# Softmax reciprocals of an attention kernel: spread by a VectorE copy and turned by two transposes instead of four fp32 matmuls

## Chip, cores and metric

One core of a Trainium2 chip runs the whole program. The metric is the device time of one execution in microseconds (us). Engine names in the rows: PE is TensorE (PEld its weight loads), DVE is VectorE, ACT is ScalarE, POOL is GpSimd, SP is SyncE.

## What is computed

The input has 8 images of 32x32 positions and 768 channels. Per image: a group norm, projections to q, k and v, a rotation of q and k, attention of 12 heads of 64 channels over 1024 positions with an added mask, a 5x5 depthwise convolution of v ("lepe"), an output projection and a residual.

```python
q = x @ wq.T + bq
k = (x @ wk.T + bk) * scaling
v = x @ wv.T + bv
lepe = conv_general_dilated(v, lepe_w, feature_group_count=C) + lepe_b   # 5x5
qk = einsum('bnld,bnmd->bnlm', theta_shift(qh, sin, cos), theta_shift(kh, sin, cos)) + mask
attn = softmax(qk, axis=-1)
out = swapaxes(einsum('bnlm,bnmd->bnld', attn, vr), 1, 2).reshape(B, H, W, -1) + lepe
return x + (out @ wo.T + bo)
```

## The kernel before

Each engine has a program of its own, written out by hand; semaphores order them. After a short preparation (weights split into two fp16 parts) every engine runs `steps`: for each of 8 images a **first** step, four **middle** steps (a hardware loop) and a **last** step, then `after(b)`, the output projection of the image. That makes 48 steps. A step t handles two heads, which lie on the 128 partitions as two halves of 64 channels; while it attends, TensorE also computes the q, k, v projections of step t + 1 in pieces (`project`, L704, `SHARE` says how many matmuls go where).

Inside a step the work is cut into slots i. Slots 0 to 15 each make one 128x1024 block of scores: `scores(i)` on TensorE (L739, into PSUM tile `ps`), the mask addition and row minimum on VectorE (L914, called min(i) here; the score is negated), the exponential on ScalarE (L643, into `prob`, with the row sums into column i of `rowsum`). Two slots later TensorE turns the block with eight 128x128 transposes (L747, into `pt`) and ScalarE copies it out (L610, `p_turned`). Four blocks (two heads by two times 128 queries) make a group g = 0 to 3 of 256 queries. `values(g, ...)` multiplies them by v (L757) into `pv[:, 0, :]`, 128 partitions (two heads by 64 channels) by 256 queries, in the slots 6, 7, 8 for g = 0, 10 to 12 for g = 1, 14 to 16 for g = 2, and all at once in slot 18 for g = 3.

The attended values have to be divided by the row sums. These lie with queries on the partitions, and are wanted with queries along the free dimension. So VectorE's `inverse(g)` takes the reciprocals of four columns (L887, `rowrec`, at the start of slots 5, 9, 13, 17), and behind the last matmul of `values(g)` TensorE multiplies each column, broadcast to 64 wide, by the identity (L765): four fp32 matmuls with 64 columns of weights and 128 moving columns, which the trace records as eight. They fill `pv[:, 1, :]`:

```python
pe.wait_ge(s_rec, t * NG + (g + 1))
for u in range(2):
    for h in range(2):
        at = NG * g + 2 * u + h
        mm = nc.tensor.matmul(pv[h * HD:(h + 1) * HD, 1, u * P:(u + 1) * P],
                              rowrec[:, at:at + 1].to_broadcast([P, HD]), ident[:],
                              start=True, stop=True)
mm.then_inc(s_pv, 1)
```

ScalarE's `inverse_out(g)` copies `pv[:, 1, :]` into the SBUF tile `inv_sb` (L615), and VectorE's `attended(g)` multiplies (L891), in slots 9, 13, 17 and 19 (`INVERSE_AT`). Behind the last L765 of a step TensorE goes on with `turn_values` (L716, transposes of the next v) and the scores of the next step.

The convolution's 25 taps are shared: ScalarE makes products (L624, `tap`) that GpSimd adds up (L544, `dw_all`, 14 additions a step); VectorE does 11 taps by itself (L877 and L880, `dw`), which GpSimd's last addition of a step takes in. VectorE also rotates q and k (L836, L841, L845; GpSimd's share is L516), computes statistics of the next image in slot 17 of all but the last step (L141: two records in a middle step, four in a first one), copies half of the turned v (L850), and starts each step with a copy of 30 columns of constants from SBUF to SBUF (L905, `dw_cols`). SyncE issues the loads, among them one of the mask for each slot.

Of the kernel before, what the change touches and what calls it, by code (L numbers as in the profile page):

```python
# [22 lines left out]
HD = C // NH  # L23
P = 128
# [3 lines left out]
NQ = 2 * NK  # L28
# [7 lines left out]
LAG = 2  # L36
NG = 4
# [10 lines left out]
FREE = 1  # L48
# [271 lines left out]
def main(nc, g, xt, mask, gavg_in, out, w_scr):  # L320
    fp32, fp16 = FP32, FP16
    cols, sin_sb, cos_sb, sign, ident = g.cols, g.sin_sb, g.cos_sb, g.sign, g.ident
    wo_sb, xn, kq, kq_swap, v_sb, pj, s_const = g.wo_sb, g.xn, g.kq, g.kq_swap, g.v_sb, g.pj, g.s_const
    with ExitStack() as ctx:
        def sb(name, shape, dt):
            return ctx.enter_context(nc.sbuf_tensor(name, shape, dt))

        def pb(name, shape, dt):
            return ctx.enter_context(nc.psum_tensor(name, shape, dt))

        def sem(name):
            return ctx.enter_context(nc.semaphore(name))
# [16 lines left out]
        rowrec = sb("rowrec", [P, NQ], fp32)  # L349
        prob = sb("prob", [P, NPROB, L], fp32)  # L350
        p_turned = sb("p_turned", [P, 2, 2, NK, GQ], fp32)
        inv_sb = sb("inv_sb", [P, GQ], fp32)
# [13 lines left out]
        pv = pb("pv", [P, 2, GQ], fp32)  # L366
# [24 lines left out]
        s_ev = sem("s_ev")  # L391
        s_pv = sem("s_pv")
        s_rec = sem("s_rec")
        s_inv = sem("s_inv")
        s_att = sem("s_att")
        s_dw = sem("s_dw")
# [295 lines left out]
        def _(pe):  # L692
# [33 lines left out]
            def step(t, b, j, jn, first, last):  # L726
# [24 lines left out]
                def values(g, k_first, k_stop):  # L751
                    if k_first == 0:
                        pe.wait_ge(s_ev, t * NQ + NG * (g + 1) + FREE)
                        pe.wait_ge(s_att, t * NG + g + FREE)
                    for k in range(k_first, k_stop):
                        for h in range(2):
                            nc.tensor.matmul(pv[h * HD:(h + 1) * HD, 0, :], v_nat[:, k, h, :],  # L757
                                             p_turned[:, g % 2, h, k, :], start=(k == 0), stop=(k == NK - 1))
                    if k_stop < NK:
                        return  # L760
                    pe.wait_ge(s_rec, t * NG + (g + 1))
                    for u in range(2):
                        for h in range(2):
                            at = NG * g + 2 * u + h
                            mm = nc.tensor.matmul(pv[h * HD:(h + 1) * HD, 1, u * P:(u + 1) * P],  # L765
                                                  rowrec[:, at:at + 1].to_broadcast([P, HD]), ident[:],
                                                  start=True, stop=True)
                    mm.then_inc(s_pv, 1)

                late = LATE if last else 0  # L770
# [51 lines left out]
        def _(dve):  # L822
# [11 lines left out]
            def rotate_cos(p, n):  # L834
                dve.wait_ge(s_swap[n], p * 32 + 32)
                nc.vector.tensor_tensor(kq[:, n, :], kq[:, n, :], cos_sb[:], ALU.mult).then_inc(s_rcos, 1)  # L836
# [22 lines left out]
            def step(t, b, j, jn, first, last):  # L859
# [25 lines left out]
                def inverse(g):  # L885
                    dve.wait_ge(s_exp, t * NQ + NG * (g + 1) + FREE)
                    nc.vector.reciprocal(rowrec[:, NG * g:NG * g + NG], rowsum[:, NG * g:NG * g + NG]).then_inc(s_rec, 1)  # L887

                def attended(g):
                    dve.wait_ge(s_inv, t * NG + (g + 1))  # L890
                    nc.vector.tensor_tensor(attended_of(j)[:, g * GQ:(g + 1) * GQ], pv[:, 0, :], inv_sb[:],  # L891
                                            ALU.mult).then_inc(s_att, 1)
# [13 lines left out]
                for i in range(NQ + 5):  # L906
# [17 lines left out]
                    if last:  # L924
                        if i == 0:
                            g.aggregate(dve, b + 1)
                        if i == 1:
                            g.deviations(dve, b + 1)
                        for c in {5: (0,), 6: (1, 2), 7: (3, 4), 8: (5,)}.get(i, ()):
                            g.low(dve, b + 1, c)  # L930
                        taps({2: 1, 3: 1, 4: 1, 9: 2, 10: 1, 11: 1, 12: 1, 13: 1, 14: 1, 15: 1}.get(i, 0))
                    else:
                        taps({2: 1, 3: 1, 4: 1, 5: 1, 6: 1, 9: 1, 13: 1, 15: 1, 16: 2, 17: 1}.get(i, 0))
                        if i == 17:
                            dve.wait_ge(s_xs[0], b * 16 * (NT - 1) + j * 16 + 16)
                            if first:
                                dve.wait_ge(g.small, (b + 1) * g.SMALL + FREE)
                            g.stats(dve, j, x_res[:].rearrange("p a n -> p (a n)"))
                            if first:
                                dve.wait_ge(s_xs[1], b * 16 + 16)  # L940
                                g.stats(dve, NT - 1, out_sb[:].rearrange("p a n -> p (a n)"))
                    for n in range(1 if last else 2):
                        if i == (16 if last else 7 + 4 * n):
                            rotate_cos(t + 1, n)
                        if i == (17 if last else 8 + 4 * n):
                            rotate_sum(t + 1, n)
                        if i == (19 if last else 10 + 4 * n):
                            rotated_low(t + 1, n)
# [10 lines left out]
            def after(b):  # L959
                for a in range(2 * NT):  # L960
# [4 lines left out]
                                            ALU.add).then_inc(s_res, 1)  # L965

            steps(dve, step, after)


# [35 lines left out]
```

## Time and profile before

| | |
|---|---|
| median of 3 runs | 4108.62 us (4104.38 to 4114.01) |
| the profiled execution: its own time | 4106.67 us |
| the profiled execution: its span | 4105.0 us |
| granted TensorE clock, mean | 0.983 of full speed |
| busy: PE, DVE, ACT, POOL | 95%, 77%, 72%, 57% |
| a middle step | 71.1 us |

The profile comes from one execution. Its span is that of the instructions; its own time adds 1.67 us around them. "Idle before us <-" at a row is time in which the engine had nothing to do before it, and what ended that. On TensorE the ends of matmuls are modelled and overlap, so a start-to-start distance, or the chain's merged durations, says more than the mean of one record.

### The profile page before, as it was taken

The numbers are of one execution on the slowest core, as the hardware profiler recorded it, in microseconds if no ns is written. First come the engines' busy times: TensorE is split into PE (matmuls) and PEld (weight loads), VectorE is DVE, ScalarE is ACT, GpSimd is POOL, SyncE is SP. The second block draws the span as 40 slices with busy tenths as digits, with TensorE's granted clock in tenths as the row PEclk, the third lists the DMA queues.
The fourth block names the chain that finished last, engine by engine and source line by source line (L and its number), as shares of the span: only waits on it lengthen the run. The fifth ranks groups of instructions, "written<-read, shape, count | busy, mean of one in ns | idle before, by whom it ended". The sixth has DMA issues, their size and how long they took to land.

```text
span 4105.0 us, 75237 instructions
## 1 busy us (share of the span) xinstructions
PE 3901.3 (95%) x24632; PEld 2266.3 (55%) x24632; DVE 3161.7 (77%) x3300; ACT 2958.1 (72%) x3947; POOL 2320.9 (57%) x972
## 2 busy tenths in 40 slices
PE   3999999999999999999999999999999999999998
PEld 1555545555455554555555564555555555455554
DVE  4788848888488884988758886688857888488883
ACT  3787848888487874888757876688756878478783
POOL 2565636666365663666645655466644666456563
PEclk9999999999999999999999999999999999999999
DMA  7655545555455545555455554555635555455553
GB/s 272 195 173 188 183 138 192 170 179 191 148 177 184 178 159 179 171 179 178 160 178 188 178 188 139 176 180 178 205 121 187 182 169 201 134 183 173 189 181 111
DMA packets 223008, 721.89 MB, mean 176 GB/s; under 512 B 31168, under 2 KB 31424, under 8 KB 218560
## 3 DMA queue, kind: packets, MB, share of 16 engines
q1 hardware_dynamic: 213952, 684.41, 51.1%
q0 software_dynamic: 8832, 34.61, 2.1%
q8 instruction: 127, 2.08, 0.2%
q14 instruction: 97, 0.79, 0.1%
HBM read 555.84 MB, written 34.60 MB: 144 GB/s over the span
## 4 chain that ended last, share of the span: by engine, by line
PE 65%; issue 13%; ACT 7%; POOL 5%; DVE 5%; SPq 2%; DMA 2%; DVEq 1%; ACTq 0%; POOLq 0%
PE pj L704 20%; PE pv L757 11%; PE ps L739 11%; PE pt L747 10%; PE ps L813 9%; POOL dw_all L544 4%; DVE ps L914 2%; ACT prob L643 2%; DMA mask_sb<-mask_in 2%; ACT p_turned L610 2%; ACT tap L624 1%; SPq L438 1%; PE pv L765 1%; PE pj L161 1%; DVE dw L880 1%
## 5 line engine op out<-in xcount | busy, mean ns | idle before, releaser
L544 POOL TENSOR_TENSOR dw_all<-dw_all,tap 128x1024 f32<-128x1024 f32 x576 | 1519.5, 2638 | 774.6 <-ACT tap L624 752.7
L704 PE MATMUL pj<-xraw,w_sb 128*128 128x512 f16 x5292 | 1277.1, 381 | 63.9 <-DMA w_sb<-w_scr 40.4
L914 DVE CUSTOM_DVE_ANT_0 ps<-ps,mask_sb 128x1024 f32<-128x1024 f32 x768 | 941.2, 1226 | 395.2 <-PE ps L739 290.0
L880 DVE SCALAR_TENSOR_TENSOR dw<-v_pad,dw_cols,dw 128x1024 f32<-128x1024 f32 x480 | 1082.2, 2254 | 3.1
L643 ACT ACTIVATE prob<-ps,neg_max 128x1024 f32<-128x1024 f32 x768 | 856.1, 1115 | 204.6 <-DVE neg_max L914 195.5
L610 ACT ACTIVATE p_turned<-pt 128x1024 f32<-128x1024 f32 x768 | 787.1, 1025 | 272.9 <-PE pt L747 272.2
L704 PEld LDWEIGHTS pj<-xraw,w_sb 128*128 128x128 f16 x5292 | 486.4, 98 | 658.9 <-issue 154.2
L747 PE MATMUL pt<-ident,prob 128*128 128x128 f32 x6144 | 813.9, 276 | 20.8 <-ACT p_turned L610 20.8
L747 PEld LDWEIGHTS pt<-ident,prob 128*128 128x128 f32 x6144 | 721.8, 143 | 200.3 <-issue 83.6
L624 ACT ACTIVATE tap<-v_pad,dw_cols 128x1024 f32<-128x1024 f32 x672 | 788.2, 1174 | 22.2 <-POOL dw_all L544 21.2
L757 PE MATMUL pv<-p_turned,v_nat 128*64 128x256 f32 x6144 | 776.7, 390 | 28.6 <-ACT p_turned L610 28.6
L757 PEld LDWEIGHTS pv<-p_turned,v_nat 128*64 128x64 f32 x6144 | 405.3, 137 | 277.3 <-issue 77.8
L739 PE MATMUL ps<-k_hihi,q_stack 128*128 128x512 f16 x1536 | 468.0, 387 | 39.4 <-issue 19.8
L739 PE MATMUL ps<-k_lolo,q_stack 128*128 128x512 f16 x1536 | 466.5, 386 | 0.0
L813 PE MATMUL ps<-o_split,wo_sb 128*128 128x512 f16 x1728 | 374.3, 379 | 0.0
L516 POOL TENSOR_TENSOR kq_swap<-kq_swap,sin_sb 128x1024 f32<-128x1024 f32 x98 | 323.6, 3302 | 45.4 <-DMA kq_swap<-kq 45.4
L526 POOL TENSOR_TENSOR o_split<-dw_all,o_split 128x1024 f32 (+1 forms) x40 | 85.2, 2129 | 398.5 <-ACT o_split L631 398.5
L813 PEld LDWEIGHTS ps<-o_split,wo_sb 128*128 128x128 f16 x1728 | 169.1, 98 | 202.1
L964 DVE TENSOR_TENSOR out_sb<-out_sb,x_res 128x512 f32<-128x512 f32 x96 | 66.5, 693 | 273.6 <-ACT out_sb L685 273.6
L845 DVE TENSOR_TENSOR kq_lo<-kq,kq_hi 128x1024 f16<-128x1024 f32 x98 | 259.5, 2648 | 13.4 <-ACT kq_hi L582 13.4
L554 POOL DMA_DIRECT2D out_t<-out_sb x96 | 52.5, 547 | 379.1 <-DVE out_sb L964 357.5
L739 PEld LDWEIGHTS ps<-k_hihi,q_stack 128*128 128x128 f16 x1536 | 146.1, 100 | 217.9 <-issue 49.0
(70 smaller groups left out, 2823.9 us busy)
## 6 DMA issues: line engine op xcount, KB each, us to landing
mask_sb<-mask_in SPq DMA_DIRECT2D x768, 512.0 KB, 3.3
kq_swap<-kq SPq DMA_DIRECT2D x196, 256.0 KB, 2.4
w_sb<-w_scr SPq DMA_DIRECT2D x50, 768.0 KB, 4.5
xraw<-xt_in SPq DMA_DIRECT2D x18, 1536.0 KB, 8.3
k_hihi<-kq_hi SPq DMA_DIRECT2D x196, 128.0 KB, 2.3
k_lolo<-kq_lo SPq DMA_DIRECT2D x196, 128.0 KB, 2.4
x_res<-xt_in SPq DMA_DIRECT2D x96, 256.0 KB, 2.9
out_t<-out_sb POOLq DMA_DIRECT2D x96, 256.0 KB, 3.0
```

Of the source, the lines that this page charges most:

```text
L516: nc.gpsimd.tensor_tensor(kq_swap[:, n, :], kq_swap[:, n, :], sin_sb[:], ALU.mult).then_inc(s_rsin, 1)
L544: nc.gpsimd.tensor_tensor(dw_all[:], tap[:, 0] if k == 1 else dw_all[:], dw[:] if k == DW_AT else tap[:, n % 2], ALU.add).then_inc(s_add, 1)
L610: nc.scalar.activation(p_turned[:, i // NG % 2, i % 2, :, i // 2 % 2 * P:(i // 2 % 2 + 1) * P], pt[:].rearrange("p a (k q) -> p (a k) q", ...
L624: nc.scalar.activation(tap[:, k % 2].rearrange("p (r c) -> p r c", c=SIDE), v_pad[:, r:r + SIDE, c:c + SIDE], ACT.Identity, scale=dw_cols[ ...
L643: nc.scalar.activation(prob[:, i % NPROB, :], ps[:, i % 2].rearrange("p a n -> p (a n)"), ACT.Exp, scale=-1.0, bias=neg_max[:, i:i + 1], a ...
L704: mm = nc.tensor.matmul(pj[:], w_sb[:, n, k, s, :], xn[:, k, m, h * HALF:(h + 1) * HALF], start=(y == 0), stop=(y == PER - 1))
L739: mm = nc.tensor.matmul(ps[:, i % 2, n, :], q_stack[:, h, q * P:(q + 1) * P], k_part[:, h, n * HALF:(n + 1) * HALF], start=(s == 0), stop= ...
L747: mm = nc.tensor.transpose(pt[:, k // 4, k % 4 * P:(k % 4 + 1) * P], prob[:, i % NPROB, k * P:(k + 1) * P], ident[:])
L757: nc.tensor.matmul(pv[h * HD:(h + 1) * HD, 0, :], v_nat[:, k, h, :], p_turned[:, g % 2, h, k, :], start=(k == 0), stop=(k == NK - 1))
L813: mm = nc.tensor.matmul(ps[:, m % 2, h, :], wo_sb[:, k, s, m * P:(m + 1) * P], o_split[:, k, r, h * HALF:(h + 1) * HALF], start=(k == 0 an ...
L880: ins = nc.vector.scalar_tensor_tensor(image, src, dw_cols[:, w:w + 1], image, ALU.mult, ALU.add)
L914: nc.vector.tensor_tensor_reduce(out=ps[:, i % 2].rearrange("p a n -> p (a n)"), in0=ps[:, i % 2].rearrange("p a n -> p (a n)"), in1=mask_ ...
```

## The change

`widened(g)` on VectorE copies the four reciprocals of a group, each repeated 64 times, into `inv_sb` (128x256), at the end of slots 5, 9, 13 and 17: in slot 17 behind everything the slot did before in first and middle steps (attended(2), one tap, the statistics). It waits for its own reciprocal (`s_rec`) and for attended(g - 1), which read `inv_sb` (`s_att`). TensorE waits for the new semaphore `s_wide` instead of `s_rec`, and transposes the two 128x128 halves of `inv_sb` into `pv[:, 1, :]` in place of the four matmuls. What follows stays: ScalarE copies `pv[:, 1, :]` back into `inv_sb`, VectorE multiplies.

```diff
--- before.py
+++ after.py
@@ -391,6 +391,7 @@
         s_ev = sem("s_ev")
         s_pv = sem("s_pv")
         s_rec = sem("s_rec")
+        s_wide = sem("s_wide")
         s_inv = sem("s_inv")
         s_att = sem("s_att")
         s_dw = sem("s_dw")
@@ -758,13 +759,9 @@
                                              p_turned[:, g % 2, h, k, :], start=(k == 0), stop=(k == NK - 1))
                     if k_stop < NK:
                         return
-                    pe.wait_ge(s_rec, t * NG + (g + 1))
+                    pe.wait_ge(s_wide, t * NG + (g + 1))
                     for u in range(2):
-                        for h in range(2):
-                            at = NG * g + 2 * u + h
-                            mm = nc.tensor.matmul(pv[h * HD:(h + 1) * HD, 1, u * P:(u + 1) * P],
-                                                  rowrec[:, at:at + 1].to_broadcast([P, HD]), ident[:],
-                                                  start=True, stop=True)
+                        mm = nc.tensor.transpose(pv[:, 1, u * P:(u + 1) * P], inv_sb[:, u * P:(u + 1) * P], ident[:])
                     mm.then_inc(s_pv, 1)
 
                 late = LATE if last else 0
@@ -885,6 +882,13 @@
                 def inverse(g):
                     dve.wait_ge(s_exp, t * NQ + NG * (g + 1) + FREE)
                     nc.vector.reciprocal(rowrec[:, NG * g:NG * g + NG], rowsum[:, NG * g:NG * g + NG]).then_inc(s_rec, 1)
+
+                def widened(g):
+                    dve.wait_ge(s_rec, t * NG + (g + 1))
+                    dve.wait_ge(s_att, t * NG + g + FREE)
+                    nc.vector.tensor_copy(inv_sb[:].rearrange("p (i c) -> p i c", c=HD),
+                                          rowrec[:, NG * g:NG * g + NG].unsqueeze(2).to_broadcast([P, NG, HD])
+                                          ).then_inc(s_wide, 1)
 
                 def attended(g):
                     dve.wait_ge(s_inv, t * NG + (g + 1))
@@ -939,6 +943,8 @@
                             if first:
                                 dve.wait_ge(s_xs[1], b * 16 + 16)
                                 g.stats(dve, NT - 1, out_sb[:].rearrange("p a n -> p (a n)"))
+                    if i >= LAG + 3 and (i - LAG - 3) % NG == 0 and i < NQ + 2:
+                        widened((i - LAG - 3) // NG)
                     for n in range(1 if last else 2):
                         if i == (16 if last else 7 + 4 * n):
                             rotate_cos(t + 1, n)
```

In the new file the lines behind `s_wide` stand one lower or, behind the removed matmuls, three higher: L765 becomes L764, L880 becomes L877, L887 becomes L884, L891 becomes L895; the copy is L889.

The end of a middle step on VectorE, before:

```order
L887 RECIPROCAL rowrec<-rowsum 128x4
L891 TENSOR_TENSOR o_split<-pv,inv_sb 128x256
L879 REGISTER_ALU
L880 SCALAR_TENSOR_TENSOR dw<-v_pad,dw_cols,dw 128x1024
L935 ISA
L141 ISA
L141 BN_STATS bn<-x_res 128x6
L141 ISA
L141 BN_STATS bn<-x_res 128x6
L890 REGISTER_ALU
L891 ISA
L891 TENSOR_TENSOR o_split<-pv,inv_sb 128x256
```

and with the change:

```order
L895 TENSOR_TENSOR o_split<-pv,inv_sb 128x256
L876 REGISTER_ALU
L877 SCALAR_TENSOR_TENSOR dw<-v_pad,dw_cols,dw 128x1024
L939 ISA
L141 ISA
L141 BN_STATS bn<-x_res 128x6
L141 ISA
L141 BN_STATS bn<-x_res 128x6
L887 REGISTER_ALU
L889 COPY inv_sb<-rowrec 128x256
L895 ISA
L895 TENSOR_TENSOR o_split<-pv,inv_sb 128x256
```

(BN_STATS is L141's statistics; `o_split<-pv,inv_sb` is `attended`, first of g = 2, at the end of g = 3.) The copy stands between the statistics and attended(3); the reciprocal of g = 3 stands five operations ahead of it, as before.

TensorE at the same place (values(3), the turning of the reciprocals, `turn_values` of the next step), before:

```order
L704 MATMUL pj<-xraw,w_sb 128x512 x4
L754 REGISTER_ALU
L757 MATMUL pv<-p_turned,v_nat 64x256 x16
L765 MATMUL pv<-ident,rowrec 64x128 x4
L714 ISA
L716 MATMUL ps<-ident,v_sb 128x128 x4
L712 REGISTER_ALU
```

and with the change:

```order
L705 MATMUL pj<-xraw,w_sb 128x512 x4
L755 REGISTER_ALU
L758 MATMUL pv<-p_turned,v_nat 64x256 x16
L764 MATMUL pv<-ident,inv_sb 128x128 x2
L715 ISA
L717 MATMUL ps<-ident,v_sb 128x128 x4
L713 REGISTER_ALU
```

Two transposes that read `inv_sb` stand where four matmuls that read `rowrec` stood; the transposes of the next v follow as before.

## Rows read from the trace of the kernel before

**Rows 1.** The page: section 1 (busy time), section 4 (chain that ended last).
```profile
PE 3901.3 (95%) x24632; PEld 2266.3 (55%) x24632; DVE 3161.7 (77%) x3300; ACT 2958.1 (72%) x3947; POOL 2320.9 (57%) x972
...
PE 65%; issue 13%; ACT 7%; POOL 5%; DVE 5%; SPq 2%; DMA 2%; DVEq 1%; ACTq 0%; POOLq 0%
```

**Rows 2.** Middle step in stretches: us; busy PE, PEld, DVE, ACT, POOL; clock, DMA, GB/s.
```profile
1182.56:1226.70 44.14, 44.14 (x282) 25.81 (x283) 38.87 (x37) 38.34 (x51) 31.50 (x12) 1.00 0.56 197
...
1246.00:1253.70 7.70, 7.51 (x41) 3.78 (x39) 6.21 (x9) 5.55 (x10) 2.27 (x1) 1.00 0.35 112
```

**Rows 3.** The chain of waits, middle step: start us, us, engine, tile, line.
```profile
1207.63 0.44 PE pv L765 x8
...
1210.33 0.87 PE pt L747 x8
...
1237.70 0.91 ACT p_turned L610
1238.61 1.07 ACT tap L624
...
1239.95 0.94 ACT p_turned L610
...
1241.01 3.67 PE pv L757 x32
1244.68 0.44 PE pv L765 x8
```

**Rows 4.** Timeline of PE, first projection of the next step that waits for ScalarE.
```profile
1253.68 2.12 PE L704 MATMUL pj<-xraw,w_sb 128*128 128x512 f16 x9 [0.19 <-ACT kq L576]
```

**Rows 5.** Timeline of DVE, end of the middle step.
```profile
1228.41 3.11 DVE L880 SCALAR_TENSOR_TENSOR dw<-v_pad,dw_cols,dw 128x1024 f32<-128x1024 f32 x1
...
1232.58 2.67 DVE L845 TENSOR_TENSOR kq_lo<-kq,kq_hi 128x1024 f16<-128x1024 f32 x1
...
1243.47 1.27 DVE L141 BATCH_NORM_STATS2 bn<-x_res 128x512 f32 x2
...
1246.96 1.35 DVE L905 COPY dw_cols<-cols 128x30 f32 x1
```

**Rows 6.** Timeline of POOL in the same stretch.
```profile
1231.81 2.37 POOL L544 TENSOR_TENSOR dw_all<-dw_all,tap 128x1024 f32<-128x1024 f32 x1 [1.38 <-ACT tap L624]
1239.75 6.01 POOL L544 TENSOR_TENSOR dw_all<-dw_all,tap 128x1024 f32<-128x1024 f32 x2 [5.58 <-ACT tap L624]
1245.91 2.36 POOL L544 TENSOR_TENSOR dw_all<-dw_all,dw 128x1024 f32<-128x1024 f32 x1
```

**Rows 7.** L905, L829 by line (ns min/median/max, first and last start); L891 by form.
```profile
L905 DVE COPY dw_cols<-cols x48: 173/1348/1368, 102.0 to 3952.5; 128x30 f32 x32, 128x30 f32<-128x30 f32 x16
...
L829 DVE TENSOR_SCALAR sin_sb<-sin_sb,sign x1: 748/748/748, 65.9 to 65.9; 128x1024 f32<-128x1024 f32 x1
...
L891 DVE TENSOR_TENSOR o_split<-pv,inv_sb 128x256 f32<-128x256 f32 x64 | 26.6, 416 | 85.6 <-ACT inv_sb L615 85.6
```

**Rows 8.** End of a first step: timelines of DVE, POOL and PE.
```profile
1173.54 1.26 DVE L141 BATCH_NORM_STATS2 bn<-out_sb 128x6 f32<-128x512 f32 x2
...
1174.79 2.36 POOL L544 TENSOR_TENSOR dw_all<-dw_all,dw 128x1024 f32<-128x1024 f32 x1
...
1169.88 3.67 PE L757 MATMUL pv<-p_turned,v_nat 128*64 128x256 f32 x32 [0.33 <-ACT p_turned L610]
```

**Rows 9.** A last step: timelines of POOL, ACT and PE.
```profile
1005.64 3.09 POOL L544 TENSOR_TENSOR dw_all<-dw_all,tap 128x1024 f32<-128x1024 f32 x1 [1.53 <-ACT tap L624]
...
1021.63 5.69 POOL L544 TENSOR_TENSOR dw_all<-dw_all,tap 128x1024 f32<-128x1024 f32 x2 [0.99 <-ACT tap L624]
...
1033.95 1.17 ACT L624 ACTIVATE tap<-v_pad,dw_cols 128x1024 f32<-128x1024 f32 x1 [2.63 <-POOL dw_all L544]
...
1036.44 3.67 PE L757 MATMUL pv<-p_turned,v_nat 128*64 128x256 f32 x32 [1.93 <-ACT p_turned L610]
```

**Rows 10.** The page: section 5, the transposes of the probabilities.
```profile
L747 PE MATMUL pt<-ident,prob 128*128 128x128 f32 x6144 | 813.9, 276 | 20.8 <-ACT p_turned L610 20.8
```

## Prediction

> **What bounds the kernel now.** The page comes first: TensorE is busy for 95% of the span, and the chain that ended last runs through it for 65% [rows 1]. A mean over unlike stretches doesn't price an edit, so the second view is the busy time by stretch of a middle step. In its longest stretch, from the first projection to the scores of slot 13, TensorE is busy for 44.14 of 44.14 us at the full granted clock [rows 2]: a matmul taken out there shortens the step. The third view is the chain of waits at the end of the step [rows 3]. There TensorE waits for ScalarE (p_turned, tap, inv_sb, p_turned, back to back), then does values(3) in 3.67 us and the reciprocals in 0.44, to 1245.12. From there it runs on into the next step with 0.19 us of idle before the projection at 1253.68 [rows 2, 4]. So the last group's reciprocals are on the path as well. The fourth view, VectorE's and GpSimd's timelines side by side [rows 5, 6], shows what the new copy meets.
>
> **What TensorE saves.** L765 takes 0.44 us a group, and eight transposes of the same shape and type as the new ones take 0.87, so 0.109 each [rows 3]: two take 0.22, and a group saves 0.22.
> - g = 0 and 1 lie in the full stretch: 0.44 us a step.
> - g = 2 saves nothing. Behind it TensorE waits for ScalarE, whose p_turned ends at 1238.61 and again at 1240.89 [rows 3]; that cover would only go if ScalarE were earlier.
> - g = 3 saves 0.22, but the wait for the copy is counted against it below.
>
> **What the copy costs by itself.** No row shows a copy of 256 columns from SBUF to SBUF. From below the 30-column copy at its shortest, 0.173 us; from above the 256-column multiplication, 0.416; a single-input operation of 1024 columns takes 0.748 [rows 7]. Between 0.173 and 0.748 a column costs 0.58 ns, so I take 0.173 + 226 x 0.58 ns = 0.30.
>
> **What the copy waits for.** The 30-column copy L905 takes 1.35 us as a rule [rows 7]. In the middle step it starts at 1246.96 and ends at 1248.31; GpSimd's last addition runs from 1245.91 to 1248.27 [rows 5, 6]. An SBUF-to-SBUF copy on VectorE thus waits until the GpSimd operation under way has ended, and is done 0.04 us behind it; with 226 more columns 0.17 behind it. The Trainium skill, page SBUF — State Buffer, section Who interferes with whom, has this as an exclusive lock on a port pair that a copy in a two-port mode shares with GpSimd. The trace agrees for L905 and doesn't show a source that repeats each element; by this rule the new copy would wait too.
>
> **Copies of g = 0, 1, 2, middle and first steps: nothing.** For g = 2 the tap before it ends at 1231.52, 0.29 us before the next addition starts (1231.81), and an operation later kq_lo (1232.58, 2.67 us) has to sit out that addition to 1234.18 anyway and ends at 1235.25, about 1.07 behind it [rows 5, 6]. A min that is 0.3 us later is taken in by that wait. The other two have the same pattern. Without it each would cost up to 0.30.
>
> **The copy of g = 3, 32 middle steps.** The statistics before it end at 1244.74 (the next instruction can start 0.08 earlier). GpSimd's pair of additions holds until 1239.75 + 6.01 = 1245.76 [rows 5, 6]. The copy is done at 1245.93; a release reaches TensorE 0.12 later (1240.89 to 1241.01 in the chain [rows 3]); two transposes, 0.22: 1246.27 instead of 1245.12, so 1.15 late. Queued behind this wait on TensorE are the transposes of v, scores(0) and the first projections; the 0.19 of idle takes in some [rows 4]. Late: 0.96. Net 0.96 - 0.44 = +0.52 a step, 32 x 0.52 = **+16.6**.
>
> **Eight first steps.** Two more statistics end at 1174.80, so the copy can start at 1174.72; GpSimd's last addition starts at 1174.79 [rows 8]. Those 0.07 us decide. I take the copy as first: done at 1175.02, transposes done at 1175.36, where L765 ended at 1169.88 + 3.67 + 0.44 = 1173.99: 1.37 late, less 0.19 and 0.44, +0.74, times 8 = **+5.9**.
>
> **Eight last steps.** The copies of g = 1 and 2 fall where an addition has just begun (1005.64, 1021.63), and wait some 2.2 us each [rows 9], and min(10) and min(14) behind them. That delays ScalarE's exponentials and taps; but GpSimd, freed of a VectorE tap in between, can be earlier. TensorE has 1.93 us of idle before values(3), set by a tap that waited 2.63 for GpSimd [rows 9], so its own saving is lost, and the copy of g = 3, which in a last step follows attended(2) at once, has the 3.67 us of values(3) to hide in. I bound this between -0.5 (additions earlier) and +1.5 (taps later), take +0.5: **+4**.
>
> **Sum.** 16.6 + 5.9 + 4 = +26.5. The profiled execution took 4106.67 us, so 4133.2; the median of the runs is 1.95 above that execution, and on its footing it is **4135**. About 0.2% (8 us) is what a measurement of this kernel can tell from no change.
>
> **Rivals**, all on that footing.
> - *A, GpSimd gets ahead in the first steps.* The copy then waits until 1177.15, the transposes end at 1177.66, 3.67 late, net +3.04 and +24.3 in eight: 4153. For it: the last instruction is only done at 1174.80, a hair behind 1174.79. Against: instructions start 0.08 before that.
> - *B, the broadcast source keeps the copy off the shared port.* It costs 0.42 at most and waits for nobody. Middle steps: done at 1245.08, transposes at 1245.42, +0.30 - 0.19 - 0.44 = -0.33, 32 times -10.6; first steps +0.86, +6.9; last 0: 4105. For it: no row has such a source. Against: L905 is the same operation between the same memories.
> - *C, faster: the step's start hides the wait.* The next step opens on VectorE with L905, which is held until 1248.3 whatever TensorE does [rows 5]. If that, the mask's landing and ScalarE set TensorE's pace there, the 1.15 cost nothing and 40 x 0.44 = 17.6 remain: 4091. It decides once that path has over a microsecond to spare against TensorE's. Against: only 0.19 of idle [rows 2, 4].
> - *D, two transposes alone don't overlap.* One transpose's record lasts 276 ns [rows 10]; two in line would be 0.55, so a group costs 0.33 more than in my sum, three groups of 40 steps +40: 4175. Against: eight go in 0.87. The Trainium skill, page TensorE: Matmul & The Clock Gate, Part 4, gives about 275 ns for one in a kernel and says that such transposes don't release the clock gate; by that figure the edit loses on TensorE itself. The trace agrees with it for the record, not for the distance, and has the full clock through stretches with transposes.
>
> **How the numbers follow.** My case 0.42 and A 0.25 (the 0.07 us lean to the copy, no more), D 0.03: slower by over 0.2%, 0.70. B 0.17: within 0.2%. C 0.13: faster. The range 4100 to 4160 takes in B, my case and A with the bounds of the last steps, and leaves out C and D, 0.16.
>
> **What would show it.** Right: transposes of one group 0.22 us in the chain; the copy's median above 0.3 us, in middle steps ending about 0.17 behind GpSimd's addition before last; a wait of TensorE for L889 in 40 steps, about 1.3 us each; a middle step of 71.6 us instead of 71.1. The copy at 0.3 to 0.4 everywhere would be B; TensorE idle before 1253.68's counterpart much as before, with a late L764, would be against me, and a middle step of 70.7 C. A wait of 3.6 us in first steps is A. A later min(14) in middle steps would show that its cover was worth less than I say.

## The result, and the profile after

The changed kernel takes 4100.47 us in the median of 22 runs, the one before 4107.32 (also 22): a ratio of 0.998 with a 95% interval of 0.9974 to 0.9987. It is faster by 6.9 us in the medians and some 8 by the ratio, where 26 us slower (4135) was forecast: at the very foot of the forecast's range, and just at its bound of 0.2%. The profiled execution has a span of 4099.4 us against 4105.0.

The page of the changed kernel, sections 1 and 4:

```profile
span 4099.4 us, 73317 instructions
...
PE 3857.3 (94%) x23480; PEld 2208.8 (54%) x23480; DVE 3198.3 (78%) x3492; ACT 2959.2 (72%) x3947; POOL 2334.1 (57%) x972
...
PE 68%; issue 13%; DVE 7%; POOL 5%; ACT 5%; DMA 1%; DVEq 0%; POOLq 0%; ACTq 0%; SPq 0%
```

TensorE has lost 44 us of busy time and VectorE gained 37 [rows 1]. The sum that the forecast made is over kinds of steps, so the first reading is how long each kind takes. A step's interval runs from its first scores record to that of the next step, and the table has the mean over the 8 images (7 for the last step, with the output projection in it). For one middle step that reads as follows on TensorE, before:

```profile
1245.98 0.59 PE L739 MATMUL ps<-k_hihi,q_stack 128*128 128x512 f16 x2
...
1317.10 0.59 PE L739 MATMUL ps<-k_hihi,q_stack 128*128 128x512 f16 x2
```

(71.12 us), and after:

```profile
1247.44 0.38 PE L740 MATMUL ps<-k_hihi,q_stack 128*128 128x512 f16 x1
...
1318.97 0.59 PE L740 MATMUL ps<-k_hihi,q_stack 128*128 128x512 f16 x2
```

(71.53).

| interval, us | before | after | a step | steps | together | forecast |
|---|---|---|---|---|---|---|
| first step | 72.00 | 72.75 | +0.75 | 8 | +6.0 | +5.9 |
| middle step | 71.12 | 71.54 | +0.42 | 32 | +13.4 | +16.6 |
| last step, output projection | 141.98 | 138.82 | -3.16 | 8 | -25.3 | +4 |

The sum is -5.9, the spans differ by -5.6. Forty of 48 steps went nearly as forecast (+19.4 together against +22.5), and the eight last ones gave back more than these lost.

**Where the forecast held.** The copy and the transposes by source line, and the end of a middle step on VectorE, GpSimd and TensorE (start us, duration us):

```profile
L889 DVE COPY inv_sb<-rowrec x192: 268/281/2452, 129.4 to 4023.0; 128x256 f32<-128x256 f32 x192
...
  PE pv L764: 52.8, 40
```

```profile
1243.80 1.27 DVE L141 BATCH_NORM_STATS2 bn<-x_res 128x512 f32 x2
1244.99 1.24 DVE L889 COPY inv_sb<-rowrec 128x256 f32<-128x256 f32 x1
...
1248.42 0.22 DVE L909 COPY dw_cols<-cols 128x30 f32 x1
...
1242.94 3.15 POOL L545 TENSOR_TENSOR dw_all<-dw_all,tap 128x1024 f32<-128x1024 f32 x1
1246.23 2.37 POOL L545 TENSOR_TENSOR dw_all<-dw_all,dw 128x1024 f32<-128x1024 f32 x1
...
1241.35 3.67 PE L758 MATMUL pv<-p_turned,v_nat 128*64 128x256 f32 x32 [0.33 <-ACT p_turned L611]
1246.29 0.44 PE L764 MATMUL pv<-ident,inv_sb 128*128 128x128 f32 x2 [1.27 <-DVE inv_sb L889]
```

The copy alone takes 0.28 us (forecast 0.30). In the middle step it starts at 1244.99, and GpSimd's addition under way ends at 1242.94 + 3.15 = 1246.09; the copy is done at 1246.23, 0.14 behind it (forecast 0.17). The broadcast source changes nothing in that. TensorE waits 1.27 us for it behind values(3) here; over the 40 first and middle steps it waits 52.8 us in all. In the first step the copy wins the race of 0.07 us against GpSimd's last addition (it starts at 1174.43, the addition at 1174.49), and it does so in all eight, with 0.27 us each; the chain of waits there:

```profile
1172.05 2.46 DVE bn L141 x4
1174.51 0.20 DVE inv_sb L889
...
1174.76 0.44 PE pv L764 x2
```

The cover over the copy of g = 2 held too: `kq_lo`, which had 2.67 us of record in [rows 5], now has 2.28. GpSimd's addition starts at 1232.14 and takes 2.36 us, so kq_lo ends 1.09 behind it, where it was 1.07 before.

```profile
1231.97 0.28 DVE L889 COPY inv_sb<-rowrec 128x256 f32<-128x256 f32 x1
...
1233.31 2.28 DVE L842 TENSOR_TENSOR kq_lo<-kq,kq_hi 128x1024 f16<-128x1024 f32 x1
```

The copies of g = 1 and 2 in last steps were held as foreseen, for 2.44 us in six of eight steps (0.28 in the other two).

**Where it failed: the opening of a last step.** TensorE there has no projections to fill its time with. It makes two blocks of scores and then waits for VectorE, which must have done its start of the step, the turned v, L905, min(0) and the aggregate of the statistics (L147), before L161 can average them. One such opening before (start us, duration us; VectorE, then TensorE, then GpSimd):

```profile
2952.19 1.32 DVE L905 COPY dw_cols<-cols 128x30 f32<-128x30 f32 x1
2953.43 1.22 DVE L914 CUSTOM_DVE_ANT_0 ps<-ps,mask_sb 128x1024 f32<-128x1024 f32 x1
...
2954.58 0.56 DVE L147 BATCH_NORM_AGGREGATE st<-bn 128x2 f32<-128x12 f32 x6
...
2951.21 0.59 PE L739 MATMUL ps<-k_hihi,q_stack 128*128 128x512 f16 x2
...
2955.19 3.13 PE L161 MATMUL pj<-st,kq 128*128 128x2 f32 x18 [1.82 <-DVE st L147]
...
2951.12 2.36 POOL L544 TENSOR_TENSOR dw_all<-dw_all,dw 128x1024 f32<-128x1024 f32 x1
```

and the same opening after:

```profile
2955.20 0.21 DVE L909 COPY dw_cols<-cols 128x30 f32<-128x30 f32 x1
2955.55 1.23 DVE L918 CUSTOM_DVE_ANT_0 ps<-ps,mask_sb 128x1024 f32<-128x1024 f32 x1
2956.70 0.56 DVE L147 BATCH_NORM_AGGREGATE st<-bn 128x2 f32<-128x12 f32 x6
...
2954.22 0.59 PE L740 MATMUL ps<-k_hihi,q_stack 128*128 128x512 f16 x2
...
2957.32 2.17 PE L161 MATMUL pj<-st,kq 128*128 128x2 f32 x18 [0.94 <-DVE st L147]
...
2953.01 2.37 POOL L545 TENSOR_TENSOR dw_all<-dw_all,dw 128x1024 f32<-128x1024 f32 x1
```

Three things are to be seen.
- *The wait was there already, and is now shorter.* From the first scores to L161 it is 3.98 us before and 3.10 after, and so in each of the eight last steps: TensorE arrives later and stands idle for 0.94 us instead of 1.82.
- *L905 is no longer held.* Before, it starts inside GpSimd's last addition and ends at 2953.51, 0.03 behind it. After, TensorE and with it VectorE's turn at L909 is so late that the addition, over at 2955.38, holds it for some 0.04 us: it takes 0.21. In the middle steps it is the same (1248.42, above), against 1.35 in [rows 5].
- *TensorE's clock.* The same 18 matmuls of L161 take 3.13 us before and 2.17 after (in the mean of the eight last steps 2.97 and 2.28). The windows view over the 20 us from the first scores (busy us of PE, PEld, DVE, ACT, POOL; then the granted clock), before and after:

```profile
2951.00:2971.00 20.00, 18.08 (x84) 13.46 (x82) 12.06 (x29) 12.87 (x17) 7.25 (x4) 0.66 0.78 292
```

```profile
2954.00:2974.00 20.00, 17.60 (x88) 12.67 (x86) 13.56 (x32) 15.29 (x21) 8.70 (x5) 0.74 0.75 283
```

The clock falls from the full level (2.4 GHz) to the half level (1.2 GHz) here, behind that idle time. Added up over the clock record, without the stretch of some 11 us in which the kernel ends, TensorE is at the half level for 133.1 us before and 109.2 after. It costs more than at this place: in the same last step of before, values(3) runs at the half level, 5.36 us instead of 3.67:

```profile
3026.72 5.36 PE L757 MATMUL pv<-p_turned,v_nat 128*64 128x256 f32 x32 [1.95 <-ACT p_turned L610]
```

That is so in 3 of 8 last steps before and in none after. Cut into pieces (means over the last steps), the interval is shorter by 1.59 us up to the scores of slot 7, by 0.33 from there to values(3), by 0.81 from values(3) to the output projection, and by 0.47 behind it.

### The profile page after: what moved, and what is told of

It reads as the page before. It is cut to its first block, busy times and chain, and to the rows that moved or that the text cites. A ratio compares the mean times of both kernels' runs of the same rounds, so it can differ in the third digit from the quotient of the medians.

```text
span 4099.4 us, 73317 instructions
## 1 busy us (share of the span) xinstructions
PE 3857.3 (94%) x23480; PEld 2208.8 (54%) x23480; DVE 3198.3 (78%) x3492; ACT 2959.2 (72%) x3947; POOL 2334.1 (57%) x972
## 4 chain that ended last, share of the span: by engine, by line
PE 68%; issue 13%; DVE 7%; POOL 5%; ACT 5%; DMA 1%; DVEq 0%; POOLq 0%; ACTq 0%; SPq 0%
PE pj L705 23%; PE ps L740 13%; PE pt L748 10%; PE ps L810 9%; PE pv L758 8%; POOL dw_all L545 4%; DVE ps L918 2%; DVE bn L141 1%; PE pv L764 1%; ACT p_turned L611 1%; DVE inv_sb L889 1%; DMA mask_sb<-mask_in 1%; PE ps L717 1%; PE pj L161 1%; ACT tap L625 1%
## 5 line engine op out<-in xcount | busy, mean ns | idle before, releaser
L877 DVE SCALAR_TENSOR_TENSOR dw<-v_pad,dw_cols,dw 128x1024 f32<-128x1024 f32 x480 | 1068.5, 2226 | 3.4
L705 PEld LDWEIGHTS pj<-xraw,w_sb 128*128 128x128 f16 x5292 | 501.3, 98 | 620.9 <-issue 128.0
L758 PE MATMUL pv<-p_turned,v_nat 128*64 128x256 f32 x6144 | 773.4, 389 | 20.9 <-ACT p_turned L611 20.9
L758 PEld LDWEIGHTS pv<-p_turned,v_nat 128*64 128x64 f32 x6144 | 403.7, 137 | 268.0 <-issue 75.7
L686 ACT ACTIVATE out_sb<-ps,cols 128x512 f32<-128x512 f32 x96 | 65.8, 686 | 271.6 <-PE ps L810 271.6
```

The costliest lines, as they stand in the source:

```text
L705: mm = nc.tensor.matmul(pj[:], w_sb[:, n, k, s, :], xn[:, k, m, h * HALF:(h + 1) * HALF], start=(y == 0), stop=(y == PER - 1))
L877: ins = nc.vector.scalar_tensor_tensor(image, src, dw_cols[:, w:w + 1], image, ALU.mult, ALU.add)
```

## Experiments

"Before" is the median of runs on the same chip; ratios are against it, with their 95% intervals. Intervals of steps are read as above. Last steps of one trace scatter: in before they run from 138.7 to 143.8 us.

| | first | middle | last | half level, us | median against before | ratio |
|---|---|---|---|---|---|---|
| before | 72.00 | 71.12 | 141.98 | 133.1 | | |
| changed kernel | 72.75 | 71.54 | 138.82 | 109.2 | 4100.47 / 4107.32 | 0.998 (0.9974 to 0.9987) |
| e1_copy_only | 71.78 | 71.12 | 141.28 | 116.1 | 4104.69 / 4108.5 | 0.9992 (0.9981 to 1.0004) |
| e4_last_only | 71.88 | 71.11 | 141.47 | 129.7 | 4098.53 / 4108.5 | 0.9974 (0.9963 to 0.9985) |
| e5_all_but_last | 72.66 | 71.55 | 140.20 | 92.2 | 4111.96 / 4108.5 | 1.0006 (0.9997 to 1.0016) |
| e3_wide_reciprocal_late | 74.42 | 72.37 | 138.73 | 102.4 | 4138.69 / 4108.5 | 1.0067 (1.0054 to 1.008) |
| e2_own_tile_early | 73.01 | 71.85 | 139.96 | 122.9 | 4121.29 / 4108.94 | 1.003 (1.002 to 1.0039) |
| e6_cols_off_port | 72.34 | 70.76 | 139.77 | 92.2 | 4075.74 / 4108.94 | 0.9911 (0.9898 to 0.9925) |
| e9_fill8 | 71.58 | 71.12 | 140.19 | 75.1 | 4086.21 / 4108.94 | 0.9943 (0.9929 to 0.9956) |
| e9_fill16 | 71.97 | 71.12 | 140.42 | 64.9 | 4092.95 / 4108.94 | 0.996 (0.9946 to 0.9973) |
| e10_wide_off_port | 72.69 | 70.76 | 141.03 | 119.5 | 4092.08 / 4105.88 | 0.9962 (0.995 to 0.9974) |
| e13_after_cols_off_port | 73.40 | 71.53 | 138.82 | 105.8 | 4100.41 / 4105.88 | 0.9983 (0.9973 to 0.9992) |
| e11_both_off_port | 71.65 | 70.20 | 139.14 | 99.0 | 4050.66 / 4105.88 | 0.9859 (0.9845 to 0.9873) |
| e12_both_off_fill | 71.08 | 70.20 | 137.71 | 51.2 | 4038.27 / 4105.88 | 0.9835 (0.9823 to 0.9848) |
| e15_late_only | 73.53 | 72.10 | 139.27 | 95.6 | 4125.07 / 4109.26 | 1.0038 (1.0026 to 1.005) |
| e14_after_fill8 | 72.61 | 71.54 | 137.59 | 54.6 | 4087.84 / 4109.26 | 0.9949 (0.9935 to 0.9963) |

### The change by parts

**e1_copy_only**: the kernel before, with the copy at the changed kernel's places, into memory that nobody reads (`wide_of`: the tail of `o_split`, in a last step `out_sb`).

```diff
+nc.vector.tensor_copy(wide_of(last, g).rearrange("p (i c) -> p i c", c=HD),
+                      rowrec[:, NG * g:NG * g + NG].unsqueeze(2).to_broadcast([P, NG, HD])
+                      ).then_inc(s_wide, 1)
```

> The four fp32 matmuls are kept; the 256-wide copy is added at the same four places, into memory nobody reads, so nothing waits for it (the reciprocals reach the output as before). Mine: the copy costs only where someone waits for it, so a middle step stays at 71.1 us (scores to scores) and the whole within 4 us of the kernel before. Rival, the copies' own time on VectorE is what lengthens a middle step: 71.4 or more, +10 us or more in all.

The middle step is 71.12 us, as before. VectorE has room for the copy, so what the change costs in a middle step is the wait of TensorE, not the work of VectorE.

**e4_last_only** and **e5_all_but_last**: copy and transposes in last steps alone, and everywhere but there.

```diff
+if last:                      # e5: if not last:
     pe.wait_ge(s_wide, ...)
     mm = nc.tensor.transpose(...)
+else:
+    pe.wait_ge(s_rec, t * NG + (g + 1))
+    mm = nc.tensor.matmul(...)
```

> The change in the eight last steps alone; first and middle steps keep the four matmuls. Theory P: what was gained in the last steps comes from how the step before hands over, not from what the last step does, so here the last steps keep their 142.0 us (within 1) and the whole is within 6 us of before. Rival Q: the last step's own copies and transposes free GpSimd and TensorE there; then last steps fall to about 139 and the whole by 20 to 25 us.

> The change in the first and middle steps alone. Theory P: first +0.7, each middle +0.4 and the last interval about -3, as in the changed kernel, so 4100 us. Rival Q: first and middle steps as slow as that, the last at 142: +18 us, 4125.

The parts add up: -10.7 and +2.5 us timed against the changed kernel's -8. Neither reading put up ahead of them holds alone: e5 took 4112 us, not 4100 or 4125, and e4 gained 10.7, neither under 6 nor 20 to 25. In e5 no last step is edited, and yet each is 1.78 us shorter (141.98 to 140.20), 14 us in eight: that comes from the hand-over by the late middle step. The first and middle steps cost 0.66 x 8 + 0.43 x 32 = 19, somewhat under the forecast's 22.5. In e4 the opening is not shorter; values(3) comes 0.77 us sooner after the scores of slot 7, so the change does save time within a last step. The output projection comes 0.81 sooner after values(3), but only 0.17 of that is in every step (16.46 to 16.29 us); the rest is that no values(3) runs at the half level there. The interval as a whole is only 0.51 shorter in the trace, within the scatter, so the size of that part rests on the timed ratios: e4's, and the changed kernel against e5 (0.998 and 1.0006), which gives some 11 us too.

**e15_late_only**: the kernel before, and nothing of the change; TensorE is only made late at the end of first and middle steps by a wait on GpSimd's addition before last.

```diff
     pe.wait_ge(s_rec, t * NG + (g + 1))
+    if g == NG - 1 and not last:
+        pe.wait_ge(s_add, t * POOL_TAPS + POOL_TAPS - 1 + FREE)
```

> The kernel before, four matmuls and no copy, but in first and middle steps TensorE waits ahead of the last group's L765 for GpSimd's addition before last, about as long as the changed kernel waits for its copy. Theory P, the last step gains from a late handing over alone: middle steps at 72.0 to 72.2 (1.2 later, less 0.19), the last interval near 140 (as with the change in all but the last steps, 140.2), the 30-column copy at about 0.2 us; 40 x 0.9 less 8 x 1.8, so +18 to +28 us. Rival: the last step's gain needs the change's own operations; last intervals at 142 and +35 us or more.

Lateness alone shortens the last step by 2.71 us (139.27) and lengthens the middle one by 0.98 (72.10). The two sides of the hand-over are there without the wide copy or a transpose. TensorE's wait at the opening falls just as in the changed kernel; the waits view (us in total, times, longest, one of them 19.6 in the preparation), before and e15:

```profile
PE pj L161 <- DVE st L147: 34.3, 9, 19.6
```

```profile
PE pj L161 <- DVE st L147: 27.2, 9, 19.7
```

That is 1.84 and 0.94 us for each of eight openings. TensorE is held up for longer here than in the changed kernel (a middle step takes 72.10 us against 71.54), and yet the same 0.94 is left: that part of the wait moves with TensorE. What lateness takes away is the rest, and e6 below shows what the rest was. L905 is free there too:

```profile
L907 DVE COPY dw_cols<-cols x48: 170/172/183, 101.7 to 3976.9; 128x30 f32 x32, 128x30 f32<-128x30 f32 x16
```

### The clock

**e9_fill8** and **e9_fill16**: the kernel before, with matmuls into a free `pv` whose results nobody reads, put in front of L161 in a last step (8; or 12, and 6 before the second averaging).

```diff
+pe.wait_ge(s_att, t * NG + FREE)
+for _ in range(8):
+    nc.tensor.matmul(pv[:].rearrange("p a q -> p (a q)"), q_stack[:, 0, 0:P],
+                     k_hihi[:, 0, 0:HALF], start=True, stop=True)
 g.average(pe, b + 1, 0)
```

> The kernel before, with 8 fp16 matmuls of 512 columns whose result nobody reads, in last steps, where TensorE waits for VectorE before the first averages (they fill pv, which is free there; 8 x 0.22 = 1.7 us in a wait of 1.8). Theory: the granted clock falls there because TensorE idles; with the wait filled it stays at full speed longer, time at the half clock falls from 133 us by tens of us, and last intervals from 142 to 139 or less: -15 to -30 us. Rival: what drops the clock is the thin work of that stretch, not this one wait: half-clock time within 15 us of 133, and the whole within 6 us.

> The same with 12 such matmuls before the first averages and 6 before the second. If the clock follows TensorE's work through the whole stretch, this has less half-clock time than 8 alone; as work in the way it costs at most (4 + 6) x 0.22 = 2.2 us a last step, 17 us in all, if the clock does not change.

Idle work gains 23 us. The opening of a last step in e9_fill8, TensorE's timeline and the windows view of 20 us from the first scores:

```profile
959.39 0.59 PE L739 MATMUL ps<-k_hihi,q_stack 128*128 128x512 f16 x2
...
961.39 1.89 PE L774 MATMUL pv<-k_hihi,q_stack 128*128 128x512 f16 x8
963.39 2.17 PE L161 MATMUL pj<-st,kq 128*128 128x2 f32 x18
```

```profile
959.40:979.40 20.00, 15.63 (x104) 10.40 (x102) 16.45 (x33) 16.33 (x23) 10.42 (x5) 1.00 0.78 295
```

L161 starts no sooner (4.00 us behind the first scores, before 3.98), but runs in 2.17 us, and the granted clock stays at 1.00. So the clock's fall is set by what TensorE does ahead of it, and costs time. More is not better: with 18 matmuls the half level holds for 10 us less still, and yet the median is 7 us above that with 8 (five runs each, whose ranges overlap: 4088.1 to 4097.7 and 4080.6 to 4094.7). They take time of their own: L161 starts 4.58 us behind the first scores.

**e14_after_fill8**: the same eight in the changed kernel.

> The changed kernel with the 8 filling matmuls ahead of the first averages. They were worth 23 us in the kernel before. If the change's gain in last steps is partly the clock's, they are worth less here, 5 to 15 us, and half-clock time falls from 109 to about 60 to 75; if the gain there is of another kind, they are worth the same 23 us: 4077.

They gain 12.7 us there (4087.84, against 4100.47), where they gained 22.7 in before. Not all of the missing 10 us is what the changed kernel had already from the clock, since the fill costs time of its own here. The same step's opening in e14:

```profile
960.06 0.59 PE L740 MATMUL ps<-k_hihi,q_stack 128*128 128x512 f16 x2
...
963.78 2.07 PE L161 MATMUL pj<-st,kq 128*128 128x2 f32 x18
```

L161 starts 3.72 us behind the first scores, where it was 3.10 in the changed kernel: 0.62 in each of eight last steps, 5 us, while in before the fill delayed nothing. So the clock's part in the change is about 5 us, and 10 at most. With the fill in both, the two kernels are equal (4086.21 and 4087.84).

### The copy made another way

**e3_wide_reciprocal_late**: the reciprocal taken 256 wide from `rowsum` at the copy's place.

```diff
-nc.vector.tensor_copy(inv_sb[:]..., rowrec[...]...)
+nc.vector.reciprocal(inv_sb[:]..., rowsum[...]...)
```

> As the changed kernel, with the copy replaced at the same place, behind the same waits, by a reciprocal of the row sums, each read 64 times (256 wide; the narrow reciprocal stays and nobody reads it). If what the copy waits for is GpSimd's addition and only an operation of the copy's kind does so, this one takes 0.4 us always, the wait of TensorE for the last group falls from 1.27 to about 0.5 us in middle steps and a middle step to 70.8. If the wait is of any VectorE operation, the median in slot 17 stays at 1.2 us and a middle step at 71.5. The handing over to the last step is then less late, so its gain should shrink to 1 or less: 4095 to 4103 in all.

```profile
L889 DVE RECIPROCAL inv_sb<-rowsum x192: 1727/1740/1754, 128.9 to 4061.2; 128x256 f32<-128x256 f32 x192
```

It is never held, but takes 1.74 us, where I had taken 0.4 from the multiplication of 256 columns. The price of an operation is not that of another with as many columns.

**e2_own_tile_early**: the copy right behind its reciprocal, into its own memory, so that it must be done long before TensorE wants it.

```diff
 inverse((i - LAG - 3) // NG)
+widened((i - LAG - 3) // NG)          # into wide_of(last, g), waits for s_pv
```

> As the changed kernel, but the copy goes into memory of its own (two halves in turn, in the o_split tile of the last head pair, in last steps in out_sb) and stands right behind its reciprocal, so that TensorE should wait for it nowhere. Mine: the wait of 1.27 us in 32 middle steps and about 1.1 in first ones is gone, the saving of g = 0 and 1 stays: a middle step at 70.7 (-0.4), a first one at 71.5, last steps between 141 and 142 since the handing over is as early as before; -18 to -25 us in all, about 4087. Rival: the copies push VectorE's mins and taps back at their new places, a middle step stays at 71.1 or more, 4105.

Slower than before. VectorE's timeline of slot 17 and what it brings for TensorE:

```profile
1316.85 2.23 DVE L892 COPY o_split<-rowrec 128x256 f32<-128x256 f32 x1
1319.01 0.41 DVE L898 TENSOR_TENSOR o_split<-pv,inv_sb 128x256 f32 x1
...
1319.47 2.81 PE L761 MATMUL pv<-p_turned,v_nat 128*64 128x256 f32 x24 [1.41 <-DVE o_split L898]
```

The copy is held by GpSimd for up to 2.26 us and now stands ahead of attended(2), for which values(3) waits. The wait for the copy is gone, and 1.41 us for what is queued behind it stands there. I had expected 4087 us, with the pushed-back work as the rival; the rival happened.

**e10_wide_off_port**: the changed kernel with the copy as a `tensor_scalar` that also writes an accumulator.

```diff
-nc.vector.tensor_copy(inv_sb[:]..., rowrec[...]...).then_inc(s_wide, 1)
+nc.vector.tensor_scalar(inv_sb[:]..., rowrec[...]..., 1.0, 0.0, ALU.mult, ALU.add,
+                        accum_out=scrap[:]).then_inc(s_wide, 1)
```

> The changed kernel with the 256-wide copy as a multiply-add that also writes an accumulator, at the same places behind the same waits. Theory: an operation of this form does not wait for GpSimd. It takes 0.4 us or so every time; TensorE waits about 0.5 us for it in slot 17 instead of 1.27; the handing over comes some 0.8 us earlier than in the changed kernel, so the 30-column copy is held again for part of it. A middle step falls from 71.54 to about 70.8, last intervals rise from 138.8 towards 141; -10 to -20 us against before, about 4093. Rival: the wait is not of the copy's form, a middle step stays at 71.5.

```profile
L890 DVE TENSOR_SCALAR_CACHE_REDUCE inv_sb<-rowrec x192: 394/406/421, 130.4 to 4014.1; 128x256 f32<-128x256 f32 x192
```

```profile
L910 DVE COPY dw_cols<-cols x48: 170/1051/1064, 102.8 to 3940.2; 128x30 f32 x32, 128x30 f32<-128x30 f32 x16
```

The wide copy is never held and the middle step takes 70.76 us. Now the 30-column copy is held again (1.05): TensorE is early. The Trainium skill, page SBUF — State Buffer, section Who interferes with whom, names copies and `tensor_scalar` as operations that can take the shared port pair, except the form of `tensor_scalar` that also writes out its accumulator. The plain copy (held) and the exception (not held) agree with these two rows and with e6 below; no run here tries a `tensor_scalar` without accumulator against GpSimd.

**e6_cols_off_port** (kernel before) and **e13_after_cols_off_port** (changed kernel): the same form for the 30-column copy.

```diff
-nc.vector.tensor_copy(dw_cols[:], cols[:, j, :]).then_inc(s_cols, 1)
+nc.vector.tensor_scalar(dw_cols[:], cols[:, j, :], 1.0, 0.0, ALU.mult, ALU.add,
+                        accum_out=scrap[:]).then_inc(s_cols, 1)
```

> The kernel before, with the 30-column copy at the head of a step replaced by a multiply-add that also writes an accumulator (same values). Theory: GpSimd's addition holds only the plain copy; this one takes 0.2 to 0.4 us every time, the first min of a step starts up to 1 us earlier, a middle step gains 0 to 0.2 (TensorE has 0.19 of idle there), and in last steps TensorE's wait for the group norm's averages falls from 1.8 us to about 0.9 or less, last interval 140 or less: -10 to -20 us. Rival: the opening of last steps is set by something else, 142 stays, within 5 us of before.

> The changed kernel with only the 30-column copy off the port. Theory: TensorE's lateness already hides that copy in the changed kernel (its median is 0.21 us there), so this edit, worth 33 us in the kernel before, is worth nothing here: within 6 us of the changed kernel, 4095 to 4107, a middle step at 71.5. Rival: the two gains are independent, 4065 to 4070.

```profile
L906 DVE TENSOR_SCALAR_CACHE_REDUCE dw_cols<-cols x48: 173/175/186, 103.5 to 3929.6; 128x30 f32 x32, 128x30 f32<-128x30 f32 x16
```

33 us in before, nothing in the changed kernel, where L909 was free already. So L905 was on the path into the next step in before, in the middle steps as well (71.12 to 70.76), and the change had paid part of its lateness there. A last step's opening in e6, where TensorE is not made late at all:

```profile
2938.07 0.59 PE L740 MATMUL ps<-k_hihi,q_stack 128*128 128x512 f16 x2
...
2941.16 2.17 PE L161 MATMUL pj<-st,kq 128*128 128x2 f32 x18 [0.94 <-DVE st L147]
```

That is 3.09 us from the scores to L161 and 0.94 of idle, as in the changed kernel (3.10, 0.94), and the last step is 2.21 us shorter than before. So the 0.88 us by which lateness shortens this opening are the hold of L905 by GpSimd, and nothing else of the wait.

**e11_both_off_port**: both forms, the wide copy in its own memory and behind attended(g - 1). **e12_both_off_fill**: the same with the eight matmuls of e9.

> Two transposes as in the change; both small copies off the port; the 256-wide one into memory of its own, behind attended of the same slot, well ahead of TensorE. Theory: no wait of TensorE for it, all savings add: a middle step 70.76 (cols off the port) less 0.36 to 0.60 for the transposes, so 70.2 to 70.4, last intervals at 139.5; about 4055 to 4062. Rival: VectorE's extra 0.4 us a group takes the place of the wait, a middle step at 70.8 and 4076.

> The same with the 8 filling matmuls ahead of the first averages of a last step. If the clock there still falls to half for a good part (92 us in all with the columns off the port), it gives another 5 to 15 us, 4045 to 4055, and half-clock time of 75 or less; with less to wait for there, up to 1.7 us a last step may be in the way, +5 at most.

In e11 nothing stands between values(3) and the transposes any more:

```profile
1229.01 3.67 PE L762 MATMUL pv<-p_turned,v_nat 128*64 128x256 f32 x32 [0.33 <-ACT p_turned L615]
1232.61 0.44 PE L768 MATMUL pv<-ident,o_split 128*128 128x128 f32 x2
```

The middle step takes 70.20 us, 0.92 less than before; of that, 0.56 came with the transposes (70.76 in e6), near the 0.66 that the forecast had for g = 0, 1 and 3. e12 is the fastest: 4038.27 us, 1.65% under the kernel before.

## Why the prediction was wrong

**The step that failed** is the term "Eight last steps": +0.5 us each, between -0.5 and +1.5, where they measured -3.16, 25.3 us in all instead of +4. The working looked at the last step's own copies and transposes, and took its opening as that of any step. What the runs showed in its place:
- *A handed-over delay has another price at each boundary.* The lateness was priced once, at 0.96 us, by the 0.19 us of idle before a middle step's projection. At the one boundary in six that leads into a last step, TensorE waits 1.8 us for VectorE behind two blocks of scores, and a late start gives 0.88 of the lateness back at once (3.98 us from the scores to L161, then 3.10): 7 us in eight steps. That is rival C's mechanism (the step's start hides the wait), which I had put against all 40 steps and dismissed by the middle step's rows alone; the row of that wait (34.3 us, 9 times) stood in the waits view. Shown by e5 and e15.
- *What gives it back is a copy that comes free.* L905, of which the prediction itself says that it is held until 1248.3 "whatever TensorE does", isn't once TensorE is late. It was part of the working, but its own time was not changed in it. Shown by L909's 0.21 us, by e15, by e13 against e6, and by e6's opening, which is as short without any lateness.
- *The clock.* TensorE's idle at that opening was followed by the half level, which costs 0.96 us in L161 alone in the step shown and 0.69 in the mean. Less idle, less of it: 133.1 to 109.2 us. By e9 and e14 some 5 to 10 us of the gain are the clock's.
- *The last step's own saving* was not lost, as I had put it by the 1.93 us before values(3) [rows 9]. Some 10.7 us by e4's ratio (6 to 15), and 11 by the changed kernel against e5. Through which wait it passes I have not followed.

The parts, 7 us of hand-over through the freed copy, 5 to 10 of clock and some 11 of the last step's own, come to 23 to 28 us against the 25.3 measured. They are settled only roughly: less idle acts on the clock too, and the traces' last steps scatter by up to 5 us. That 4100 lies in the forecast's range at all is luck: its foot took in rival B, which did not happen.

**What held.** The copy's own time (0.28, forecast 0.30); its being held until GpSimd's addition ends, and done 0.14 us behind it (0.17); nothing for the copies of g = 0 to 2 in middle steps (e1: 71.12); the wait of TensorE, 1.27 us in a middle step and 52.8 in 40 steps; the race of 0.07 us in first steps, with +0.75 us against +0.74 (means; the first steps of one trace scatter by 1.8 us, so that the two agree so closely is chance). The middle steps were over-sized by 3 us of 16.6; I put that down to L905, which comes free there too, but no run took it by itself. The transposes of a group last 0.37 us in the merged chain, not 0.22, but the projection behind them is shorter by the overlap (L758's group, start us, us):

```profile
1207.30 1.01 PE pv L758 x8
1208.31 0.37 PE pv L764 x2
1208.68 1.29 PE pj L705 x6
```

**The rivals.** A (GpSimd ahead in first steps) did not happen: +0.75 us, not +3.04. B (a source that keeps the copy off the port) fell with the row 268/281/2452; its time, 4105, was nearer than mine for another reason. C had the mechanism that decides the sign, at 8 boundaries instead of 40 and in part at the others, and left out the clock that goes with it. D (two transposes that don't overlap) fell: 0.44 us on both records together and a middle step of 71.54. The granted clock stands at the full level through the middle steps here too, where the transposes stand among other matmuls. No run here has a stretch of transposes alone, so the rule of the Trainium skill, page TensorE: Matmul & The Clock Gate, Part 4, that transposes don't release the clock gate, is neither shown nor refuted by them. Its figure of about 275 ns is for a bf16 transpose; the fp32 record here lasts 276 [rows 10], and two of them 0.44 together.

## What to carry to other kernels

When a change makes one engine late at the end of a step, price the hand-over at each kind of boundary apart, with the waits view of the step that follows. Where that step's start hangs on something that does not move with the late engine, here a copy held until GpSimd's addition ends, the lateness is free up to that much (0.88 us). It is not free up to the whole wait that the view shows: 0.94 of 1.84 us stayed however late TensorE was. Look for small SBUF-to-SBUF copies on VectorE that last many times their shortest; taking a 30-column one out of GpSimd's way was worth 33 us here, four times the whole change. And where TensorE idles and the granted clock falls behind it, the idle costs more than its own length.

## What was not expected of the hardware

- A VectorE reciprocal of 128x256 takes 1.74 us, six times the copy of the same shape (0.28) and four times the multiplication (0.42); at 4 columns it is 0.17.
- Eight matmuls of no use, put where TensorE waited 1.8 us, kept its clock at the full level through the opening of a last step and gained 23 us of 4109; with 18 it was 16 us, and with 8 in the changed kernel 13.
- The copy with an accumulator takes 0.406 us for 256 columns and 0.175 for 30, each with a second record of 0.08 behind it, and is never held; the plain one takes 0.28 and 0.17, and up to 2.45 when held.
